# Moving the dequantization of feed-forward weights: no weight chunk beside the value projection and the first products, one chunk in every woven attention step

## Chip, cores, metric

One Trainium2 chip, one core of it. The metric is the device time of the core in microseconds (us). Engines: TensorE (PE in the profile, its weight loads PEld), VectorE (DVE), ScalarE (ACT), GpSimd (POOL), SyncE (SP, which here issues every DMA).

## What is computed

A decoder layer in float32: grouped-query attention with a sliding window of 64, then a feed-forward block whose weights are 4-bit codes, each followed by a residual add and a layer norm.

```python
q = (x @ wq.T)...; k = (x @ wk.T)...; v = (x @ wv.T)...      # x (8,256,512), 32 query heads, 8 kv heads, head size 128
s = q k^T * scale, masked to j <= i and i - j < 64; p = softmax(s); o = p v
x = layernorm(x + o @ wo.T)
Wg, Wu, Wd = dequant(codes, absmax)                          # NF4_CODE[q] * absmax of its block of 64
h = silu(x Wg^T) * (x Wu^T);  out = layernorm(x + h Wd^T)    # inner size 1792
```

## The kernel before

**Precision.** A float32 product is made of three passes on TensorE over a high and a low part. ACT makes a high part (a copy to float32r), DVE or POOL the low part (a subtraction). This holds for the inputs, the weights, the probabilities, the contexts and the dequantized weights.

**Stages.** (1) Values: 16 token tiles `j`, 24 matmuls each (L639), taken out of the banks by ACT and DVE (`take_v`) and stored by SP (`store_v`) from a ring of three buffers. (2) First products: 32 of the 280 products of the q/k projections (`product`, L659, six matmuls each). Seven products, slots 0 to 6, make a round; ACT keeps a copy of a bank after slots 0, 2 and 4, DVE combines banks after slots 1, 4 or 5, and 6, and product 3 of a round waits for the combination after slot 1. (3) Woven steps `n` = 0 to 63, one for each kv head and batch: scores, softmax, context and output projection, with four or five products placed among them in steps 0 to 56 ("places" 0 to 4). (4) Feed-forward: 28 steps `s`, 48 matmuls for gate and up (L795) and 24 for down (L814) in each.

**Chunks.** The feed-forward weights are dequantized in 84 chunks of 256 columns, beside the other work, and parked in HBM, from where `load_ffn` takes them. A chunk `f` passes through these hands, in this order:

- SP loads its codes (`load_codes`, L383), its scales (`load_absmax`, L390) and later stores its result (`park`, L396);
- ACT packs the codes to bytes (`pack`, L897), DVE takes four bits of them (`take_bits`, L1140), ACT makes eight tiles of candidate values (`pair_values`, L911), DVE merges these in three predicated copies (`merge`, L1154);
- POOL multiplies by the scales and splits into high and low part (`scale`, three instructions on L1387).

The chunks of stages 1 to 3 ("mid") have one buffer of each kind. So `pair_values(f)` waits for `take_bits(f)` and for `scale(f-1)`, `load_absmax(f)` for `scale(f-1)`, and `load_codes(f+1)` for `pack(f)`. In SP's program these three stand together, in `mid_chunk(f)`:

```python
def mid_chunk(f):
    if f > 0:
        park(f - 1)          # waits for scale(f-1)
        load_absmax(f)
    if f + 1 < MID:
        load_codes(f + 1)
```

Before, chunks 0 to 6 stand in value tiles 3, 5, ..., 15 (`V_CHUNK`), chunks 7 to 10 at products 4, 11, 18 and 25 (`R_CHUNK`), and 27 chunks in the even woven steps from 2 to 56 except 24 (`MID_STEPS`). The remaining 46 stand in feed-forward steps 0 to 21, two in most, three in steps 10 and 21.

**Order of the work.** Each engine runs a list written out by hand, strictly in order. Within woven step `n`, before:

- ACT: split of the probabilities of step n-1, `exps(n,0)`, place 0, first half of `pair_values`, `exps(n,1)`, place 1, second half, `split_context(n-1)`, place 2, splits of w_o, `split_qk(n+2)`, place 3, `pack(f+1)`, place 4.
- DVE: split of the probabilities, `softmax_max(n,1)`, `invert_sum(n,0)`, place 0, `add_y`, place 1, `invert_sum(n,1)`, `add_y`, `split_context(n-1)`, place 2, `softmax_max(n+1,0)`, place 3, `merge(f)`, `take_bits(f+1)`, place 4.
- POOL: `normalize(n,0)`, place 0, `normalize(n,1)`, places 1 and 2, splits of w_o, `split_qk(n+2)`, place 3, place 4, splits of w_o, `scale(f)`.
- PE: `scores(n,1)`, place 0, `project_out(n-2,0)`, place 1, `project_out(n-2,1)`, `context(n-1)`, place 2, `scores(n+1,0)`, place 3, `turn_probs(n)` (L694, waits for `normalize(n,1)`), place 4.
- SP: `load_qk(n+2)`, place 0, `mid_chunk(f)` ahead of place 1, place 2 with `load_v(n+1)`, places 3 and 4.

`after(p)` is what an engine does for product `p` at its place: on ACT copies (`s_sb`, `c_sb`) and one high part of a later weight, on DVE the combination and low parts, on POOL sums and low parts of weights, on SP stores and loads.

## Time and profile before

| | us |
|---|---|
| median of 3 runs (lowest, highest) | 1728.56 (1726.89, 1731.11) |
| profiled execution, its own time | 1730.29 |
| its span, first to last instruction | 1728.2 |

| engine | busy us | share |
|---|---|---|
| PE | 1600.1 | 93% |
| DVE | 1209.0 | 70% |
| POOL | 1032.2 | 60% |
| ACT | 999.6 | 58% |

PE is busy 93% of the span at a mean granted clock of 0.971. A busy share is an average over four stages with different limits. In the rows below, a timeline row gives start and duration in us, engine, line, operation and, in brackets, the idle time of the engine before it and what ended it.

### The profile page before, as it was taken

To read this page: it belongs to the slowest core of one execution; us is meant where nothing else is said; L and a number is where in the kernel's file an instruction comes from. 1 tells how busy PE (TensorE), PEld (TensorE's weight loads), DVE (VectorE), ACT (ScalarE), POOL (GpSimd) and SP (SyncE) were. 2 spreads that over 40 slices of the span, in tenths; PEclk is the share of its full clock that TensorE was granted. 3 is DMA by queue.
4 is the path that set the end of the run, shared out by engine and by line. 5 is a ranking of instruction groups with operands and counts; after the bars stand their busy time and mean duration, and the time that the engine had idled before them with its cause. 6 is when DMAs were issued, how large, how long until landed. Compare 5 with 4: busy or idle time off the path is not lost.

```text
span 1728.2 us, 25826 instructions
## 1 busy us (share of the span) xinstructions
PE 1600.1 (93%) x7792; PEld 1335.4 (77%) x7792; DVE 1209.0 (70%) x2731; ACT 999.6 (58%) x2952; POOL 1032.2 (60%) x1038
## 2 busy tenths in 40 slices
PE   8855799999999999999999999999999998999997
PEld 6644578788788778788788788788788886888885
DVE  6545478688778778787787877867767667577535
ACT  5534477676676676676676666656455444454312
POOL 2335677677777677777776776846035545454414
PEclk9988799999999999999999999999999999999998
DMA  8784454454554655565545545536132342323302
GB/s 283 246 292 156 144 186 150 144 167 145 165 160 141 197 174 151 155 220 191 156 140 172 164 138 161 160 116 220 52 117 82 122 138 70 131 76 136 113 1 97
DMA packets 169561, 260.51 MB, mean 151 GB/s; under 512 B 15056, under 2 KB 131920, under 8 KB 169424
## 3 DMA queue, kind: packets, MB, share of 16 engines
q1 hardware_dynamic: 169424, 258.86, 46.8%
q8 instruction: 64, 1.05, 0.2%
q14 instruction: 73, 0.60, 0.1%
HBM read 169.67 MB, written 89.13 MB: 150 GB/s over the span
## 4 chain that ended last, share of the span: by engine, by line
PE 71%; DVE 12%; DMA 5%; ACT 4%; issue 4%; POOL 2%; SPq 2%; DVEq 0%; ACTq 0%; POOLq 0%
PE ps L659 19%; PE ps L719 17%; PE ps L795 15%; PE ps L814 8%; PE ps L707 4%; DVE pair_value_mid L1154 3%; PE ps L674 3%; PE ps L694 2%; DVE probs L1169 2%; DMA code_sb_mid<-codes 1%; DMA qk_raw<-qk_scr 1%; PE ps L639 1%; DMA code_sb_late<-codes 1%; PE ps L676 1%; DVE c_sb L1086 1%
## 5 line engine op out<-in xcount | busy, mean ns | idle before, releaser
L659 PE MATMUL ps<-xc,wc 128*128 128x512 f32 x1680 | 458.3, 411 | 81.7 <-DVE c_sb L1086 56.0
L659 PEld LDWEIGHTS ps<-xc,wc 128*128 128x128 f32 x1680 | 307.8, 195 | 149.4 <-issue 67.4
L719 PE MATMUL ps<-wo_parts,o_parts 128*128 128x512 f32 x1536 | 370.5, 394 | 0.0
L719 PEld LDWEIGHTS ps<-wo_parts,o_parts 128*128 128x128 f32 x1536 | 291.6, 191 | 62.0
L795 PE MATMUL ps<-x_parts,ffn_w 128*128 128x512 f32 x1344 | 309.6, 389 | 0.0
L795 PEld LDWEIGHTS ps<-x_parts,ffn_w 128*128 128x128 f32 x1344 | 252.1, 188 | 52.3
L1387 POOL TENSOR_TENSOR hid<-hid_f,hid 128x512 fp32r<-128x512 f32 x56 | 101.5, 1831 | 270.6 <-ACT hid L825 270.6
L938 ACT ACTIVATE probs<-probs,neg_max 128x128 f32<-128x128 f32 x512 | 198.9, 397 | 101.8 <-DVE neg_max L1174 101.8
L1387 POOL TENSOR_TENSOR probs<-probs,row_inv 128x512 f32<-128x512 f32 x128 | 135.6, 1060 | 165.2 <-DVE row_inv L1180 164.2
L1086 DVE TENSOR_TENSOR acc<-ps,acc 128x512 f32<-128x512 f32 x240 | 158.7, 683 | 72.1 <-PE ps L719 63.8
L1387 POOL TENSOR_TENSOR q_parts<-qk_raw,q_parts 128x512 fp32r<-128x512 f32 x128 | 173.1, 1373 | 0.0
L814 PE MATMUL ps<-ffn_w,hid 128*128 128x512 f32 x672 | 158.5, 392 | 7.3 <-DVE acc L1086 7.3
L1154 DVE COPY_PREDICATED pair_value_late<-code_bits_late,pair_value_late 128x1024 f32<-128x1024 uint8 x138 | 156.8, 1136 | 7.9 <-ACT pair_value_late L911 4.8
L814 PEld LDWEIGHTS ps<-ffn_w,hid 128*128 128x128 f32 x672 | 127.0, 189 | 34.9 <-issue 7.3
L911 ACT ACTIVATE pair_value_late<-code_bits_late 128x256 f32<-128x256 uint8 x368 | 117.5, 405 | 49.1 <-POOL w_split_late L1387 46.6
L1154 DVE COPY_PREDICATED pair_value_mid<-code_bits_mid,pair_value_mid 128x1024 f32<-128x1024 uint8 (+2 forms) x114 | 134.3, 1178 | 2.6
L674 PE MATMUL ps<-k_parts,q_parts 128*128 128x256 f32 x512 | 126.5, 325 | 1.9 <-DVE row_max L1169 1.9
L1387 POOL TENSOR_TENSOR wc<-w_raw,wc 128x256 fp32r<-128x256 f32 x120 | 98.2, 821 | 46.8 <-ACT wc L825 46.6
L1051 ACT ACTIVATE silu_g<-ps 128x512 f32<-128x512 f32 x56 | 33.2, 594 | 159.6 <-PE ps L795 159.6
L1169 DVE CUSTOM_DVE_ANT_0 probs<-ps,probs 128x128 f32<-128x128 f32 x512 | 118.3, 287 | 4.4
L825 ACT ACTIVATE wc<-w_raw 128x256 fp32r<-128x256 f32 x200 | 81.9, 412 | 60.0 <-PE ps L659 58.7
L1086 DVE TENSOR_TENSOR c_sb<-ps,s_sb 128x512 f32<-128x512 f32 x120 | 81.9, 683 | 47.9 <-PE ps L659 30.5
(81 smaller groups left out, 2758.7 us busy)
## 6 DMA issues: line engine op xcount, KB each, us to landing
qk_scr<-c_sb SPq DMA_DIRECT2D x160, 256.0 KB, 3.0
qk_raw<-qk_scr SPq DMA_DIRECT2D x64, 640.0 KB, 4.8
v_parts<-v_scr SPq DMA_DIRECT2D x192, 128.0 KB, 2.6
ffn_w<-ffn_parts SPq DMA_DIRECT2D x21, 1024.0 KB, 8.6
w_raw<-w_units SPq DMA_DIRECT2D x40, 512.0 KB, 4.8
v_scr<-v_stage SPq DMA_DIRECT2D x32, 512.0 KB, 4.3
wo_raw<-w_o SPq DMA_DIRECT2D x32, 512.0 KB, 4.6
ffn_parts<-w_split_late SPq DMA_DIRECT2D x46, 256.0 KB, 2.8
```

Of the source, the lines that this page charges most:

```text
L659: mm = nc.tensor.matmul(to, wc[:, slot, s, k, :], xc[:, slot, m, k, :], start=(slot in (0, 1, 3) and k == 0 and n == 0), stop=(k == 1 and ...
L674: nc.tensor.matmul(score[:, j, :, :], q_parts[n % 2][:, HI, c, j, :], k_parts[n % 2][:, :, ws:ws + P], start=True, stop=False)
L719: mm = nc.tensor.matmul(Y[tt], o_parts[:, s, h, tt * P:(tt + 1) * P], wo_parts[:, (HQ * gq + h) % WO_RING, m, :], start=(h == 0 and k == 0 ...
L795: mm = nc.tensor.matmul(GU[2 * c + kind], w[:, st_, i, col:col + P], xp[tb // 2][:, mv, k, (tb % 2) * 512:(tb % 2) * 512 + 512], start=(k ...
L814: mm = nc.tensor.matmul(DOWN[tt], hid[(s - 1) % 2][:, st_, c, tt * P:(tt + 1) * P], w[:, mv, 4 + c, :], start=(c == 0 and n == 0), stop=(c ...
L825: return nc.scalar.activation(dst, src, ACT.Copy)
L911: pair = nc.scalar.activation(ck.buffer("pair")[:, k, :], ck.buffer("bits")[:, 0, :], ACT.Copy, bias=base, scale=slope)
L938: e = nc.scalar.activation(at_, at_, ACT.Exp, bias=neg_max[:, c, j:j + 1], scale=SCALE, accum_out=row_sum[:, c, j:j + 1])
L1086: return nc.vector.tensor_tensor(dst, a, b, ALU.add)
L1154: nc.vector.copy_predicated(view[:, :, 0, :], ck.buffer("bits")[:, level:level + 1, :].broadcast_to([P, 8 >> level, CW]), view[:, :, 1 << ...
L1169: m = nc.vector.tensor_tensor_reduce(out=tile, in0=score[:, j, 0, :], in1=tile, scale=1.0, scalar=-3.4e38, op0=ALU.add, op1=ALU.max, accum ...
L1387: return nc.gpsimd.tensor_tensor(dst, a, b, op)
```

## The change

It takes all chunks out of the value tiles and the first products, and gives a chunk to every busy woven step from 2 to 56 except 23, 24 and 25. Counted from the code this makes 52 mid chunks (21 in steps 2 to 22, 31 in steps 26 to 56) and leaves 32 to the feed-forward, one or two in each of its steps 0 to 21, never three; the change's own words say 51 and 33. Within a woven step it makes all eight tiles of `pair_values` in one run between place 0 and `exps(n,1)`, moves `pack(f+1)` up to stand right behind them, moves `merge(f)` and `take_bits(f+1)` on DVE from behind place 3 to behind place 1, ahead of `invert_sum(n,1)`, and moves `mid_chunk(f)` on SP from ahead of place 1 to ahead of place 0. POOL's `scale(f)` stays last in the step. The first `pack(0)` stands at product 14, the first `take_bits(0)` at product 16.

```diff
-V_CHUNK = {j_: f_ for f_, j_ in enumerate((3, 5, 7, 9, 11, 13, 15))}
-R_CHUNK = {p_: len(V_CHUNK) + f_ for f_, p_ in enumerate((4, 11, 18, 25))}
-FIRST_CHUNKS = len(V_CHUNK) + len(R_CHUNK)
-MID_STEPS = [n_ for n_ in range(2, STEPS) if busy(n_) and n_ % 2 == 0 and not min(SWITCH_STEPS) <= n_ <= max(SWITCH_STEPS) + 1]
+MID_STEPS = [n_ for n_ in range(2, STEPS) if busy(n_) and not min(SWITCH_STEPS) <= n_ <= max(SWITCH_STEPS) + 1]
+MID_CHUNK = {n_: f_ for f_, n_ in enumerate(MID_STEPS)}
+MID = len(MID_STEPS)
...
                 for place in PLACES:
-                    if place == 1:
+                    if place == 0:
                         if n in MID_STEPS:
                             mid_chunk(MID_CHUNK[n])
...
-            def pair_values(f, first, end):
+            def pair_values(f):
...
-                if first == 0:
-                    act.wait_ge(bits_ready, f + 1)
-                    if ck.before("pair"):
-                        act.wait_ge(w_split_ready, f - ck.before("pair") + 1)
+                act.wait_ge(bits_ready, f + 1)
+                if ck.before("pair"):
+                    act.wait_ge(w_split_ready, f - ck.before("pair") + 1)
-                for k in range(first, end):
+                for k in range(8):
...
                 placed(0)
                 if n in MID_STEPS:
-                    pair_values(MID_CHUNK[n], 0, 4)
+                    pair_values(MID_CHUNK[n])
+                    if MID_CHUNK[n] + 1 < MID:
+                        pack(MID_CHUNK[n] + 1)
                 if n < STEPS:
                     exps(n, 1)
                 placed(1)
-                if n in MID_STEPS:
-                    pair_values(MID_CHUNK[n], 4, 8)
...
                 placed(3)
-                if n in MID_STEPS[:-1]:
-                    pack(MID_CHUNK[n] + 1)
...
                 placed(1)
+                if n in MID_STEPS:
+                    f = MID_CHUNK[n]
+                    merge(f)
+                    if f + 1 < MID:
+                        take_bits(f + 1)
                 if n < STEPS:
                     invert_sum(n, 1)
...
                     placed(3)
-                    if n in MID_STEPS:
-                        f = MID_CHUNK[n]
-                        merge(f)
-                        if f + 1 < MID:
-                            take_bits(f + 1)
                     placed(4)
```

## Rows read from the trace of the kernel before

**Rows 1.** Stretches: length; busy us of PE, PEld, DVE, ACT, POOL; clock, DMA share, GB/s.

```profile
7.11:111.69 104.58, 94.52 (x385) 75.36 (x386) 61.44 (x87) 53.31 (x123) 40.50 (x39) 0.97 0.82 277
...
133.97:221.76 87.79, 61.59 (x223) 46.44 (x224) 46.98 (x81) 41.69 (x117) 60.00 (x67) 0.84 0.48 155
...
249.78:577.62 327.84, 317.22 (x1663) 269.58 (x1662) 256.38 (x680) 225.51 (x707) 241.27 (x249) 0.99 0.51 158
...
650.68:1149.83 499.15, 479.37 (x2497) 406.60 (x2496) 387.12 (x1024) 337.25 (x1055) 356.71 (x366) 0.99 0.52 161
...
1245.28:1715.56 470.28, 462.96 (x2049) 382.49 (x2047) 297.22 (x412) 204.66 (x544) 210.66 (x198) 0.99 0.28 94
```

**Rows 2.** Chain that ended last: gate and up of one feed-forward step, full clock.

```profile
1309.95 10.88 PE ps L795 x48
```

**Rows 3.** Timeline of ACT, value stage, round one chunk.

```profile
44.27 2.56 ACT L911 ACTIVATE pair_value_mid<-code_bits_mid 128x256 f32<-128x256 uint8 x8 [3.42 <-POOL w_split_mid L1387]
50.22 0.42 ACT L825 ACTIVATE code_u_mid<-code_sb_mid 128x256 uint8<-128x256 uint8 x1 [3.38 <-DMA code_sb_mid<-codes]
```

**Rows 4.** Timeline of POOL and SP at the same chunk: last of `scale`, then code load.

```profile
43.12 1.06 POOL L1387 TENSOR_TENSOR w_split_mid<-pair_value_mid,w_split_mid 128x256 fp32r<-128x256 f32 x1
...
46.59 0.59 SPq L383 DMA_DIRECT2D code_sb_mid<-codes  x1
```

**Rows 5.** Timeline of ACT and PE, end of the values.

```profile
118.91 0.42 ACT L825 ACTIVATE code_u_mid<-code_sb_mid 128x256 uint8<-128x256 uint8 x1 [10.59 <-DMA code_sb_mid<-codes]
...
133.97 2.90 PE L659 MATMUL ps<-xc,wc 128*128 128x512 f32 x6 [19.56 <-ACT s_sb L825]
```

**Rows 6.** Timeline of DVE and PE, third round of the first products.

```profile
167.11 3.82 DVE L1154 COPY_PREDICATED pair_value_mid<-code_bits_mid,pair_value_mid 128x1024 f32<-128x1024 uint8 x3
...
171.03 0.98 DVE L1140 TENSOR_TENSOR code_bits_mid<-code_u_mid,bit_of 128x256 int32<-128x256 int32 x1
...
172.76 5.46 PE L659 MATMUL ps<-xc,wc 128*128 128x512 f32 x12 [5.13 <-DVE c_sb L1086]
...
178.99 3.23 PE L659 MATMUL ps<-xc,wc 128*128 128x512 f32 x13 [0.78 <-ACT s_sb L825]
```

**Rows 7.** Timeline of PE, woven step 7, behind a merge in step 6.

```profile
319.65 2.90 PE L659 MATMUL ps<-xc,wc 128*128 128x512 f32 x6 [3.06 <-DVE c_sb L1086]
...
322.35 4.24 PE L719 MATMUL ps<-wo_parts,o_parts 128*128 128x512 f32 x12
```

**Rows 8.** Code loads in the woven steps: issue to landing, min/median/max.

```profile
DMA to landing us min/median/max: 2.6/3.7/5.4
```

**Rows 9.** Timeline of ACT, DVE and POOL: from `exps(n,1)` to `normalize(n,1)`.

```profile
306.33 0.39 ACT L938 ACTIVATE probs<-probs,neg_max 128x128 f32<-128x128 f32 x1
...
308.00 0.18 DVE L1180 RECIPROCAL row_inv<-row_sum 128x4 f32<-128x4 f32 x1 [1.54 <-ACT probs L938]
...
308.26 1.04 POOL L1387 TENSOR_TENSOR probs<-probs,row_inv 128x512 f32<-128x512 f32 x1 [0.80 <-DVE row_inv L1180]
```

**Rows 10.** POOL alone, `normalize(n,1)` to its list's end, steps 41 to 48.

```profile
1011.22:1028.29 17.07, 13.02 (x13) 1.00 0.28 85
sum 98.18, POOL 82.27; mean POOL 10.28
```

**Rows 11.** Timeline of POOL: `scale` at the end of step 48, first and last instruction.

```profile
1026.04 0.73 POOL L1387 TENSOR_TENSOR pair_value_mid<-pair_value_mid,absmax_sb_mid 128x256 f32<-128x256 f32 x1
...
1027.55 0.74 POOL L1387 TENSOR_TENSOR w_split_mid<-pair_value_mid,w_split_mid 128x256 fp32r<-128x256 f32 x1
```

**Rows 12.** Timeline of ACT in step 49: where `pair_values` would stand.

```profile
1023.57 0.42 ACT L825 ACTIVATE wc<-w_raw 128x256 fp32r<-128x256 f32 x1
```

**Rows 13.** Feed-forward step 10, three chunks: piece of the chain, ACT, PE.

```profile
1416.67 10.93 DMA code_sb_late<-codes
...
1427.62 0.42 ACT L825 ACTIVATE code_u_late<-code_sb_late 128x256 uint8<-128x256 uint8 x1 [5.79 <-DMA code_sb_late<-codes]
...
1441.57 7.21 PE L814 MATMUL ps<-ffn_w,hid 128*128 128x512 f32 x24 [6.50 <-DVE acc L1086]
```

More of the change, by code:

```diff
@@ L428, in load_xs @@
                 if slot == 0:
-                    sp.wait_ge(w_split_ready, FIRST_CHUNKS + sum(n < min(SWITCH_STEPS) for n in MID_STEPS))
+                    sp.wait_ge(w_split_ready, sum(n < min(SWITCH_STEPS) for n in MID_STEPS))
                 what = X_SECOND[slot]
@@ L897, in pack @@
                 copy(ck.buffer("u8")[:, :], low_bytes).then_inc(packed, 1)
-            def pair_values(f, first, end):
+            def pair_values(f):
                 ck = Chunk(f)
-                if first == 0:
-                    act.wait_ge(bits_ready, f + 1)
-                    if ck.before("pair"):
-                        act.wait_ge(w_split_ready, f - ck.before("pair") + 1)
-                    if FIRST_CHUNKS <= f < MID and MID_STEPS[f - FIRST_CHUNKS] > max(SWITCH_STEPS):
-                        act.wait_ge(xc_lo, 3 * SLOTS)
-                for k in range(first, end):
+                act.wait_ge(bits_ready, f + 1)
+                if ck.before("pair"):
+                    act.wait_ge(w_split_ready, f - ck.before("pair") + 1)
+                if f < MID and MID_STEPS[f] > max(SWITCH_STEPS):
+                    act.wait_ge(xc_lo, 3 * SLOTS)
+                for k in range(8):
                     base, slope = code_lines()[k]
@@ L912, in pair_values @@
                                                 bias=base, scale=slope)
-                if end == 8:
-                    pair.then_inc(pairs_ready, 1)
+                pair.then_inc(pairs_ready, 1)
             def split_qk(n):
@@ L975, in _ @@
                     split_xv(j + 2)
-                if j == 2:
-                    pack(0)
                 take_v(2 * j)
@@ L984, in _ @@
                         split_w(0, slot)
-                if j in V_CHUNK:
-                    pair_values(V_CHUNK[j], 0, 8)
-                    pack(V_CHUNK[j] + 1)
                 take_v(2 * j + 1)
@@ L992, in _ @@
                     split_wo(0, (12, 13, 22, 23).index(p))
-                if p in R_CHUNK:
-                    pair_values(R_CHUNK[p], 0, 4)
-                if p - 1 in R_CHUNK:
-                    pair_values(R_CHUNK[p - 1], 4, 8)
-                    pack(R_CHUNK[p - 1] + 1)
+                if p == 14:
+                    pack(0)
                 if p == SLOTS * rounds_of(0) + 6:
@@ L1055, in ffn @@
                         for f in chunks[c:c + 1]:
-                            pair_values(f, 0, 8)
+                            pair_values(f)
                             if f + 1 < CHUNKS:
@@ L1065, in ffn @@
                     for f in chunks[2:]:
-                        pair_values(f, 0, 8)
+                        pair_values(f)
                         if f + 1 < CHUNKS:
@@ L1241, in _ @@
                     split_xv(j + 2)
-                if j == 2:
-                    take_bits(0)
                 take_v(2 * j)
@@ L1251, in _ @@
                 take_v(2 * j + 1)
-                if j - 1 in V_CHUNK:
-                    merge(V_CHUNK[j - 1])
-                    take_bits(V_CHUNK[j - 1] + 1)
-            merge(V_CHUNK[TT - 1])
-            take_bits(V_CHUNK[TT - 1] + 1)
             for p in range(AHEAD):
                 after(p)
-                if p - 3 in R_CHUNK:
-                    merge(R_CHUNK[p - 3])
-                    take_bits(R_CHUNK[p - 3] + 1)
+                if p == 16:
+                    take_bits(0)
                 if p == AHEAD - 2:
@@ L1484, in _ @@
                             split_w(0, slot)
-                if j - 1 in V_CHUNK:
-                    scale(V_CHUNK[j - 1])
-            scale(V_CHUNK[TT - 1])
             for p in range(AHEAD):
@@ L1491, in _ @@
                     split_wo(0, (12, 13, 22, 23).index(p))
-                if p - 3 in R_CHUNK:
-                    scale(R_CHUNK[p - 3])
                 if p == SLOTS * rounds_of(0) + 6:
```

6 lines of the change are left out of this document (removed).

## The prediction

> **What bounds the kernel now.** I read the stretches first [rows 1], to see what share of each stage PE loses, then the timelines of the engines around each chunk. In the feed-forward 48 matmuls take 10.88 us, 0.227 us each, without a gap [rows 2]; that is PE's pace at the full clock, and 72 of them, a step, take 16.32. Against it:
>
> - Values: 384 matmuls x 0.227 = 87 us of work in a stretch of 104.6 us. The reader should see ACT stand still twice at a chunk, for POOL's `scale` of the chunk before and for the codes' DMA [rows 3].
> - Between values and products PE stands 19.6 us for a copy by ACT, which is late because a code load took ACT's time before it, 10.6 us of idleness [rows 5].
> - First products: PE is busy 61.6 of 87.8 us at a clock of 0.84. Product 3 of a round waits 5.1 us for a combination that stands behind `merge` and `take_bits` on DVE, and the 12 matmuls after it take 5.46 us where 2.72 is the full pace [rows 6].
> - Woven steps: 327.8 us for 20 steps and 499.2 us for 30, so 16.54 us a step. PE is busy 96% of it [rows 1]. PE bounds this stage; one step in eight loses some 3 us to a merge, and as much again to slower matmuls behind the gap [rows 7].
> - Feed-forward: 470.3 us where 28 x 16.32 = 457 would do, 3.5 of the difference being transposes.
>
> **What the change does, part by part.** The sum is made against the profiled execution, 1730.3 us; the median of the runs is 1.7 us lower.
>
> *Values.* Seven chunks go. The stalls of ACT at a chunk end, and PE should keep 24 x 0.227 = 5.44 us a tile. Of the 17.6 us above the work I leave 3 to the start-up, whose DMAs stay (a choice): 90 instead of 104.6 us, a gain of 14.5. Next is late: the stores of `v_stage`, behind eight large DMAs that stay in tile 13. I give them 4 of PE's 19.6 us; so product 2 starts near 97 + 3 + 4 = 104 instead of 134.0. Gain so far 30 us. Bounds: the stores cost nothing (34), or 12 us (22).
>
> *First products.* Four chunks go. What is left of the gaps of a round is 0.8 us before slot 5 [rows 6] and about 0.4 before slot 2: 7 x 1.36 + 1.2 = 10.7 us a round where it is 17.9 now (134.0 to 181.8 for 19 products is 47.8, and 19/7 x 10.7 = 29). Gain 19. From there to the first `turn_probs` at 221.8 us there are 40.0 us, of which the last chunk's merge and the slow matmuls are about 17; the q and k of the first two steps become late next, since their store, load and split now stand in a shorter stretch; I leave them 6 (a choice between 0 and 12). Gain 11. Together 60 us, bounds 50 and 65. `pack(0)` and `take_bits(0)` here cost 0.4 us on ACT and 1.0 on DVE, beside products; if not covered they cost that.
>
> *Feed-forward.* 46 chunks become 32, and no step has three. Every fourth step the codes' DMA lands some 11 us after issue, behind the loads of weights, and ACT stands for it; PE felt this in the step with three chunks, where it stood 6.5 us and then took 7.21 us for 24 matmuls instead of 5.44 [rows 13], 8.3 us together. The whole stage is 470.3 - 457 - 3.5 = 9.8 us over its pace. I count 9 us; bounds 0 and 10.
>
> *Woven steps: the work.* 26 further chunks, each with 4.4 to 4.9 us on DVE, 3 on ACT and 2.25 on POOL [rows 6, 3, 11]. DVE is busy 643.5 us in 50 steps, 12.9 a step, and gets 2.3 more: 15.2 of 16.5. Alone this would still fit. The stall of one step in eight goes, as the merge no longer stands ahead of that combination: up to 6 us in 8 steps.
>
> *Woven steps: the waits.* This decides. Let S be the end of `scale` of step n-1, the last thing in POOL's list. In step n, three things wait for it: `pair_values`, `park` on SP, and behind `park`, in SP's order, the scales and the codes of the next chunk. `pack(f+1)` waits for these codes, and now stands ahead of `exps(n,1)`. So the chain runs from S through the codes' landing to ACT's exponentials, DVE's `invert_sum(n,1)`, POOL's `normalize(n,1)`, and through the rest of POOL's list to the next S. Before, `pack` stood behind place 3 and chunks came every second step, so this chain had two steps of time; in the value stage, where `pack` stood right behind the pairs, the trace shows it waiting. The terms:
>
> - S to the issue of the code load, with `park` and two scale loads ahead of it: 46.59 - 44.18 = 2.4 us [rows 4].
> - Issue to landing: 3.7 us, from 2.6 to 5.4 in these steps [rows 8].
> - Start of `pack` to start of the exponentials: 0.3 us [rows 3]. These to DVE's reciprocal 1.67 us, to `normalize` 0.26 us [rows 9].
> - POOL's work from there to the end of its list: 82.3 us in eight steps, with four scales; four more, of 2.25 us each (1026.04 to 1028.29 [rows 11]), make 91.3, so 11.4 a step [rows 10]. The last of these stretches, with a chunk, is busy 13.0 us [rows 10].
> - POOL waiting inside its list for ACT, whose work behind the exponentials starts late too: I take 0.4 us; between 0 and 1.5.
>
> Sum: 2.4 + 3.7 + 0.3 + 1.7 + 0.3 + 11.4 + 0.4 = 20.2 us a step. PE needs 15.9 us of it (796.6 / 50 [rows 1]) and DVE 15.2, so neither ends it. That ACT gets there in time is shown by step 49: the last work ahead of the pairs is at 1023.6 [rows 12], while S is at 1028.3 even now, 4.7 us later [rows 11]. The early merge helps nothing, as POOL comes to `scale` when its own list allows. Between chunk steps there are 50 such intervals, the two first (2 to 3, 26 to 27) shorter by 2.6 each: 50 x 20.2 - 5 = 1005 us instead of 827, a loss of 178.
>
> Behind `pack` on ACT are queued `exps(n,1)`, `split_context`, `split_qk`; for these wait DVE, POOL and, at `turn_probs`, PE. Behind `park` on SP are stores of `c_sb` and the loads of v and weights, needed a step or more later; I cost them at nothing, and some 1 us a step if that cover is gone.
>
> Sum: 1730.3 - 60 - 9 + 178 = 1839; against the median 1838.
>
> Where the trace speaks of the codes' way (3.4 us of ACT's idleness behind the pairs [rows 3]), the Trainium skill's page "DMA: Bandwidth & Descriptors", under "Rules for kernel authors", says the same against this change: issue a transfer early, compute, and wait for it late. Here issue and wait stand 3 us apart, so by that rule nearly the whole fixed part of the transfer is exposed, and by the row it is. Its fit for a single transfer (2.0 us and the bytes at 436 GB/s, given for another way of issuing) would make 128 KB land in 2.3 us, as an estimate, and the total near 1768 us.
>
> **Rivals.**
>
> A, *faster, the chain is hidden.* Place: the wait of `pack` ahead of `exps(n,1)`. If S came before ACT's place 0, or the code load did not stand behind `park`, steps would go at PE's pace. The 6 us in eight steps would be won, 50 x 0.75 = 37, so 1730 - 69 - 37 = 1624 us. For it speak ACT's busy share of 68% and POOL's of 72% in these steps [rows 1]. Against it speaks the in-order queue of SP. The point from which it decides: the whole is slower than before once a step takes over (1730 + 5 - 1730 + 69 + 827) / 50 = 18.0 us, and the shortest chain that the rows allow, with a landing of 2.6 and no wait inside POOL's list, is 18.7. Chance 0.05.
>
> B, *faster, DVE bounds.* If POOL's list and the chain overlapped after all, DVE with 15.2 us of work a step and some 2 us of waits for ACT would set 17.2 us: 50 x 0.66 = 33 us lost, 1694 us in all. For it: DVE has the most added work. Against it: what its list does while it waits for pairs and codes is nothing, and POOL's list comes after. Chance 0.05.
>
> C, *slower still, PE's clock.* PE would stand 4 to 5 us in each step ahead of `turn_probs`. Rows show what follows such a gap: after 3.06 us of idleness 18 matmuls take 6.6 instead of 4.1 us [rows 7], and the products after gaps of 5 us run for 12 matmuls at the lower of the two levels (1.2 GHz) [rows 6], the stage at 0.84 of the clock. So PE's 15.9 us become some 18.4, still under 20.2, and my forecast holds this case at no cost; but where PE's late end delays ACT's place 0 past S, 1 to 2 us a step are added: 1915 us. Chance 0.10. The Trainium skill's page "TensorE: Matmul & The Clock Gate", under "HAM oscillation", tells of a kernel whose every tile begins at the low clock after a wait for a DMA; by it the gaps of each step would be paid a second time, which is this rival.
>
> D, *the change does less than it says.* The counts of chunks from the code are 52 and 32; a difference of one chunk is 4 us.
>
> **The numbers.** My forecast has 0.80, A and B 0.05 each, C 0.10. Predicted 1838 us. The chain's own bounds: 18.7 us (landing 2.6, no wait) gives 1765; with a landing of 5.4 it is 21.9, 1923. The first-products bounds add 10. The range 1765 to 1925 takes in my forecast and most of C and leaves out A and B. Faster by over 0.3% (about what a measurement of this kernel can tell from no change) has A and B, 0.10; the same 0.01; slower 0.89.
>
> **What the profile after would show.** Right: ACT's `pack` of mid chunks idle before it each step, ended by the codes' DMA; `turn_probs` waiting for POOL's probabilities; steps of about 20 us; `pair_values` released by `w_split`; product 2 starting near 104 us and the first `turn_probs` near 161; clock of the woven steps under 0.99; no gap of 6 us in the feed-forward. Wrong: `pack` without idle time ahead of it (A), DVE over 95% busy (B), PE over 95% busy at a clock under 0.85 (C), or values that still take 104 us.

## The result, and the profile after

The kernel after takes 1774.18 us (median of four runs, 1770.17 to 1776.44) where the kernel before takes 1729.49 (1726.89 to 1731.11): 1.0254 times as long, 95% interval 1.0231 to 1.0278. The profiled execution took 1776.44 us, its span 1774.4 at a mean clock of 0.959. It is slower, inside the range, but by 45 us where 110 were forecast.

Table, from the traces, of where the 46.1 us between the two profiled executions lie. T(n) is the start of `turn_probs(n)`, at which the stretches of [rows 1] end too.

| us | to T(2) | T(2) to T(22) | T(22) to T(26) | T(26) to T(56) | to the feed-forward | feed-forward and end |
|---|---|---|---|---|---|---|
| before | 249.8 | 327.8 | 73.1 | 499.2 | 95.4 | 483.0 |
| after | 192.2 | 376.8 | 69.8 | 569.6 | 92.3 | 473.7 |
| change | -57.6 | +49.0 | -3.3 | +70.4 | -3.1 | -9.3 |

The forecast had -60 up to T(2), +178 for the 50 woven steps together where +119.4 came, -9 for the feed-forward, and nothing for the two stretches of -3.

First the same stretches of the kernel after: length; busy us of PE, PEld, DVE, ACT, POOL; clock, DMA share, GB/s. They are the values, what lies between them and product 2, the products up to T(0), the 20 and the 30 woven steps, the feed-forward.

```profile
7.07:96.98 89.91, 89.91 (x385) 74.34 (x386) 44.84 (x68) 38.80 (x71) 30.30 (x27) 1.00 0.94 326
96.98:103.62 6.64, 2.74 (x13) 1.96 (x12) 2.01 (x3) 2.45 (x5) 0.00 (x0) 1.00 0.79 314
103.62:164.43 60.81, 53.47 (x222) 41.47 (x223) 24.76 (x63) 32.08 (x83) 41.58 (x49) 0.94 0.61 192
...
192.21:569.05 376.84, 333.50 (x1663) 280.58 (x1662) 268.34 (x715) 251.04 (x797) 251.81 (x280) 0.95 0.49 152
...
638.87:1208.48 569.61, 505.94 (x2497) 426.58 (x2496) 406.16 (x1084) 375.27 (x1189) 372.11 (x414) 0.93 0.49 155
...
1300.76:1761.47 460.71, 460.71 (x2049) 381.83 (x2047) 241.51 (x356) 165.51 (x418) 162.26 (x156) 1.00 0.23 80
```

Against [rows 1] the reader sees two stages repaired and one broken. In the values PE is busy without a hole, the clock of the first products rose from 0.84 to 0.94, and the feed-forward is one unbroken run of PE. But the 50 woven steps take (376.84 + 569.61) / 50 = 18.93 us each, where they took 16.54, and no engine is nearer to its limit in them: PE has fallen from 96% to (333.5 + 505.9) / 946.5 = 89% busy, DVE is at 71%, ACT at 66%, POOL at 66%. That is a loop of waits, not work.

The totals of the waits of these 30 steps name its links; columns: us in all, times, longest.

```profile
POOL probs L1360 <- DVE row_inv L1161: 171.7, 45, 9.1
ACT code_u_mid L818 <- DMA code_sb_mid<-codes: 70.3, 29, 6.0
PEld ps L687 <- POOL probs L1360: 37.3, 10, 5.4
```

And the timeline of step 49 shows it once round; columns as in [rows 3], from the last instruction of `scale` of step 48.

```profile
1072.57 0.74 POOL L1360 TENSOR_TENSOR w_split_mid<-pair_value_mid,w_split_mid 128x256 fp32r<-128x256 f32 x1
...
1073.40 2.56 ACT L903 ACTIVATE pair_value_mid<-code_bits_mid 128x256 f32<-128x256 uint8 x8 [0.85 <-issue]
...
1075.29 0.58 SPq L380 DMA_DIRECT2D code_sb_mid<-codes  x1
...
1075.99 2.59 DVE L1135 COPY_PREDICATED pair_value_mid<-code_bits_mid,pair_value_mid 128x1024 f32<-128x1024 uint8 x3 [0.57 <-ACT pair_value_mid L903]
...
1079.31 0.42 ACT L818 ACTIVATE code_u_mid<-code_sb_mid 128x256 uint8<-128x256 uint8 x1 [3.35 <-DMA code_sb_mid<-codes]
...
1081.30 0.18 DVE L1161 RECIPROCAL row_inv<-row_sum 128x4 f32<-128x4 f32 x1 [1.11 <-ACT probs L929]
...
1081.56 1.04 POOL L1360 TENSOR_TENSOR probs<-probs,row_inv 128x512 f32<-128x512 f32 x1 [7.02 <-DVE row_inv L1161]
...
1083.41 1.07 PE L687 MATMUL ps<-ident,probs 128*128 128x128 f32 x8 [2.32 <-DVE o_parts L1064]
```

`scale` ends at 1073.3; ACT starts the pairs at once. SP still has `park` and the scales to issue and comes to the codes at 1075.29. `pack` stands idle for them for 3.35 us, behind `pack` the exponentials, behind these DVE's reciprocal, and behind that POOL, idle for 7.02 us with the rest of its list and the next `scale` still to do. The merge of 2.59 us runs inside this idleness. PE's `turn_probs` comes last. It needs the probabilities and the low part of the contexts (`o_parts`); here the wait that ended last was the one for `o_parts`, which stands behind the same exponentials.

### The profile page after: what moved, and what is told of

Read it like the earlier page. It is cut to its first block, busy times and chain, and to the rows that moved or that the text cites. A ratio compares the mean times of both kernels' runs of the same rounds, so it can differ in the third digit from the quotient of the medians.

```text
span 1774.4 us, 25826 instructions
## 1 busy us (share of the span) xinstructions
PE 1627.3 (92%) x7792; PEld 1359.9 (77%) x7792; DVE 1139.2 (64%) x2731; ACT 996.0 (56%) x2952; POOL 974.6 (55%) x1038
## 4 chain that ended last, share of the span: by engine, by line
PE 44%; POOL 20%; DMA 9%; issue 9%; ACT 7%; DVE 6%; SPq 4%; ACTq 0%; POOLq 0%; DVEq 0%
PE ps L788 17%; PE ps L807 8%; PE ps L652 7%; DMA code_sb_mid<-codes 7%; PE ps L712 5%; POOL q_parts L1360 4%; ACT probs L929 3%; POOL w_split_mid L1360 3%; POOL wo_parts L1360 3%; SPq L387 3%; PE ps L632 2%; POOL wc L1360 2%; POOL w_tmp L1360 2%; PE ps L687 2%; POOL w_raw L1360 2%
## 5 line engine op out<-in xcount | busy, mean ns | idle before, releaser
L652 PE MATMUL ps<-xc,wc 128*128 128x512 f32 x1680 | 477.9, 426 | 53.5 <-ACT s_sb L818 27.7
L652 PEld LDWEIGHTS ps<-xc,wc 128*128 128x128 f32 x1680 | 322.0, 204 | 120.2 <-issue 40.7
L712 PE MATMUL ps<-wo_parts,o_parts 128*128 128x512 f32 x1536 | 366.2, 391 | 0.0
L1360 POOL TENSOR_TENSOR hid<-hid_f,hid 128x512 fp32r<-128x512 f32 x56 | 85.0, 1539 | 315.9 <-ACT hid L818 315.9
L1135 DVE COPY_PREDICATED pair_value_mid<-code_bits_mid,pair_value_mid 128x1024 f32<-128x1024 uint8 x156 | 137.3, 880 | 67.6 <-ACT pair_value_mid L903 63.3
L903 ACT ACTIVATE pair_value_mid<-code_bits_mid 128x256 f32<-128x256 uint8 x416 | 133.2, 404 | 66.6 <-POOL w_split_mid L1360 38.7
L667 PE MATMUL ps<-k_parts,q_parts 128*128 128x256 f32 x512 | 132.3, 336 | 9.7 <-DVE row_max L1150 9.6
L687 PE MATMUL ps<-ident,probs 128*128 128x128 f32 x512 | 81.1, 311 | 58.7 <-DVE o_parts L1064 58.7
L687 PEld LDWEIGHTS ps<-ident,probs 128*128 128x128 f32 x512 | 69.6, 161 | 75.8 <-POOL probs L1360 63.8
L1067 DVE TENSOR_TENSOR c_sb<-ps,s_sb 128x512 f32<-128x512 f32 x120 | 82.3, 685 | 65.9 <-PE ps L652 56.8
L667 PEld LDWEIGHTS ps<-k_parts,q_parts 128*128 128x128 f32 x512 | 102.3, 200 | 20.0 <-POOL q_parts L1360 8.1
```

The source lines that it names most:

```text
L652: mm = nc.tensor.matmul(to, wc[:, slot, s, k, :], xc[:, slot, m, k, :], start=(slot in (0, 1, 3) and k == 0 and n == 0), stop=(k == 1 and ...
L667: nc.tensor.matmul(score[:, j, :, :], q_parts[n % 2][:, HI, c, j, :], k_parts[n % 2][:, :, ws:ws + P], start=True, stop=False)
L687: mm = nc.tensor.transpose(turn_bank(n, bp)[:, at_:at_ + P], probs[n % 2][:, c, j * P:(j + 1) * P], ident[:, :])
L712: mm = nc.tensor.matmul(Y[tt], o_parts[:, s, h, tt * P:(tt + 1) * P], wo_parts[:, (HQ * gq + h) % WO_RING, m, :], start=(h == 0 and k == 0 ...
L903: pair = nc.scalar.activation(ck.buffer("pair")[:, k, :], ck.buffer("bits")[:, 0, :], ACT.Copy, bias=base, scale=slope)
L1067: return nc.vector.tensor_tensor(dst, a, b, ALU.add)
```

## The experiments

In the steps below, S is the end of POOL's `scale` of one step, N the start of `normalize(n,1)` of the next. A step of the loop is S to N, plus POOL's list from N to the next S. "A step" without more is the mean over the 50 of the table.

### Is it the loop? e1_pack_late and e7_split_absmax

The first takes the code load's wait out of the loop: `pack(f+1)` and `take_bits(f+1)` go back behind place 3; all else stays. (`take_bits` needs what `pack` makes, so the two move together.)

```diff
                     pair_values(MID_CHUNK[n])
-                    if MID_CHUNK[n] + 1 < MID:
-                        pack(MID_CHUNK[n] + 1)
...
                 placed(3)
+                if n in MID_STEPS[:-1]:
+                    pack(MID_CHUNK[n] + 1)
...
                     merge(f)
-                    if f + 1 < MID:
-                        take_bits(f + 1)
...
                     placed(3)
+                    if n in MID_STEPS and MID_CHUNK[n] + 1 < MID:
+                        take_bits(MID_CHUNK[n] + 1)
```

> Changed kernel, only pack(f+1) on ACT and take_bits(f+1) on DVE put back behind place 3; still a chunk in every step, pairs in one run, early merge. Theory (a step's length is a loop: end of scale, code load behind park, pack, exponentials, normalize, rest of POOL's list, scale): the 5.0 us from scale to pack shrink to the pairs' 2.6, so scale to normalize falls from 7.7 to about 4.7 us, the loop to some 16 us, and PE's own pace of 16 to 16.5 us takes over: about 1655 us (1635 to 1690). Rival (the doubled density of chunk work on DVE, ACT and POOL sets the step): stays within 10 us of 1774.

Measured: 1677.33 us, 0.9697 [0.9669, 0.9725] of before. A step takes 16.95 us; the 20 and the 30 steps, same columns as above:

```profile
191.87:532.44 340.57, 320.71 (x1663) 271.88 (x1662) 276.88 (x716) 252.91 (x799) 254.72 (x280) 0.98 0.54 167
600.43:1107.20 506.77, 478.20 (x2498) 405.54 (x2497) 417.73 (x1085) 377.30 (x1190) 376.60 (x413) 0.99 0.55 174
```

With `pack` and `take_bits` behind place 3, the change would gain 52 us instead of losing 45; so the wait of `pack`, in its place ahead of `exps(n,1)`, is worth 97 us.

The second makes the loop longer by a known dose: the scales, which SP issues between `park` and the codes, come in four transfers instead of two.

```diff
-                for half in range(2):
-                    sp.dma_start(ck.buffer("absmax")[64 * half:64 * half + 64, :],
...
+                rows = 32 if f < MID else 64
+                for part in range(P // rows):
+                    sp.dma_start(ck.buffer("absmax")[rows * part:rows * part + rows, :],
...
```

> Changed kernel, but the scales of a mid chunk are loaded by four transfers of 32 partitions instead of two of 64, the same bytes; that puts two more DMA issues (some 1.3 us) on SP between park and the code load. Theory (each step's length is the loop through the code load): every step but those paced by something else gets 1.3 us longer, so 40 to 70 us more than 1774: 1815 to 1845. Rival (the code load has slack, something else sets the step): within 10 us of 1774.

Measured: 1790.24 us, 1.0347 [1.0278, 1.0416]; 16 us more than the kernel after, under the 1815 to 1845 expected. The dose was smaller than meant. S to the issue of the codes grew by 0.77 us, but the codes then land sooner:

```profile
DMA to landing us min/median/max: 2.0/2.2/5.1
```

against these of the kernel after, same view (code loads of the woven steps):

```profile
DMA to landing us min/median/max: 2.4/2.6/5.9
```

On the mean the landing is shorter by 0.42, and S to N longer by 0.33 us. The interval S to S grew by 0.29 (18.98 to 19.27). What is added to this path comes out of the step nearly one to one (0.29 for 0.33), as a loop has it; an ordinary hidden wait would have swallowed it. Why the codes land sooner here is open.

### Which way through SP? e2_codes_first, e3_scale_early, e12_scale_and_sp_early

In e2, `mid_chunk` issues the codes ahead of `park` and the scales, so they no longer wait for `scale`.

```diff
             def mid_chunk(f):
+                if f + 1 < MID:
+                    load_codes(f + 1)
                 if f > 0:
                     park(f - 1)
                     load_absmax(f)
-                if f + 1 < MID:
-                    load_codes(f + 1)
```

> Changed kernel, only SP's order within mid_chunk turned round: load_codes(f+1) ahead of park(f-1) and load_absmax(f), so the codes no longer stand behind the wait for scale. Theory (loop through the code load): pack finds its codes, scale to normalize about 5.0 us instead of 7.7, loop 16.3 us, total about 1665 us (1640 to 1700). Rival (density of work): within 10 us of 1774. Rival (what holds ACT is the pairs' own wait for scale, not the codes): above 1730.

Measured: 1725.76 us, 0.9977 [0.9962, 0.9993]. It gains 48 us over the kernel after, half of what e1 does, and misses the 1640 to 1700 expected: a step still takes 17.82 us. The codes are now issued 3.1 us ahead of S on the mean instead of 2.0 behind it, but they also take longer to land (4.9 us on the mean instead of 3.0), and in 14 of 49 steps `pack` still waits for them. Twelve of these are the steps with n mod 8 = 1 or 5; in them SP had just waited 4.2 to 5.3 us to issue the load of w_o, until POOL's `split_wo` was through. So `park` was not the only thing ahead of the code load.

In e3, POOL does `scale` right behind `normalize(n,1)` instead of last.

```diff
                 normalize(n, 1)
+                if n in MID_STEPS:
+                    scale(MID_CHUNK[n])
                 placed(1)
...
                     split_wo(gq, 1)
-                if n in MID_STEPS:
-                    scale(MID_CHUNK[n])
```

> Changed kernel, only POOL's scale(f) moved from the end of the step's list to right behind normalize(n,1). Theory (loop through the rest of POOL's list): the loop is then 7.7 us to normalize, 1.05 for it and 2.3 for scale, 11 us, and no longer bounds; PE's pace returns, about 1650 us (1630 to 1690), although pack may still wait some us for its codes. Rival (density of work, or ACT's wait for the codes by itself): 1750 or more.

Measured: 1775.64 us, 1.0265 [1.0231, 1.03], the same as the kernel after. This expectation failed. S now comes early, the pairs no longer wait, and nothing is gained. SP's timeline beside step 49 says why:

```profile
1067.25 0.35 SPq L479 DMA_DIRECT2D wo_raw<-w_o  x1
1067.64 0.43 SPq L463 DMA_DIRECT2D qk_raw<-qk_scr  x1
1068.12 0.57 SPq L393 DMA_DIRECT2D ffn_parts<-w_split_mid  x1
1068.73 1.42 SPq L387 DMA_DIRECT2D absmax_sb_mid<-absmax  x2
1070.19 0.67 SPq L380 DMA_DIRECT2D code_sb_mid<-codes  x1
```

`scale` had ended at 1058.8, but SP comes to `park` only at 1068.12, behind `load_qk(n+2)` and, in this step, the load of w_o ahead of it, which had to wait until POOL's `split_wo` ended at 1067.22. ACT's `pack` starts at 1075.55, after 5.33 us of idleness for the codes. What SP waits for, over the 30 steps from T(26) (us in all, times, longest):

```profile
SPq L463 <- POOL q_parts L1360: 134.7, 23, 13.5
...
SPq L479 <- POOL wo_parts L1360: 44.3, 7, 6.8
```

In 23 of the 30 steps its load of q and k waits until POOL's `split_qk(n+1)` is through with the buffer, and in 7 the load of w_o ahead of it waits for `split_wo`. In POOL's list these stand nearly as late as `scale` did. So a second edge leads from POOL's list to SP and the codes, almost as long as the first. In e12 `mid_chunk` also goes ahead of `load_qk(n+2)`, though not of the load of w_o, which SP issues at the end of the step before:

```diff
             for n in range(STEPS):
+                if n in MID_STEPS:
+                    mid_chunk(MID_CHUNK[n])
...
                 if n + 2 < STEPS:
                     load_qk(n + 2)
```

> The experiment with the early scale (1776 us) and one edit more: mid_chunk on SP stands ahead of load_qk(n+2). Pack stays ahead of exps(n,1). Theory (the early scale alone won nothing because the code load then waited on SP behind load_qk(n+2), which waits for POOL's split_qk(n+1): the same loop through POOL's list by another edge): both edges are gone, the codes are there when pack comes, steps of 16.5 to 17 us, 1650 to 1690 us. Rival (ACT's pack ahead of the exponentials costs by itself, or the scales or DVE bound): above 1740.

Measured: 1702.07 us, 0.9839 [0.9818, 0.9859]; a step of 17.42 us. The second edge is there and is worth 73.6 us against e3. The time lies above the 1650 to 1690 expected, and a step is 0.47 us longer than in e1. `pack` still waits for its codes in 19 of 49 steps. In 12 of them (n mod 8 = 1 or 5) SP had just stood 5.2 to 6.8 us at the load of w_o, which is still ahead of `mid_chunk`; in the other seven (3 mod 8) a wait of some 2 us at the store of `c_sb` is the last one ahead of the codes. Of SP's waits in the 30 steps, the one at the load of w_o (us in all, times, longest):

```profile
SPq L479 <- POOL wo_parts L1359: 52.2, 9, 6.8
```

An order with `mid_chunk` ahead of this load too wasn't tried.

### What does the place of the merge do? e4_merge_late, e5_old_order, e11_before_merge_early

The prediction costed the early merge at nothing. In e4 the merge and `take_bits` go back behind place 3 on DVE, `pack` stays early.

```diff
                 placed(1)
-                if n in MID_STEPS:
-                    f = MID_CHUNK[n]
-                    merge(f)
-                    if f + 1 < MID:
-                        take_bits(f + 1)
...
                     placed(3)
+                    if n in MID_STEPS:
+                        f = MID_CHUNK[n]
+                        merge(f)
+                        if f + 1 < MID:
+                            take_bits(f + 1)
```

> Changed kernel, only merge(f) and take_bits(f+1) put back behind place 3 on DVE; pack stays early. Theory (loop, and POOL's instructions get longer where DVE's predicated copies run beside them, which the early merge avoids as it runs while POOL waits): POOL's busy time from normalize to the end of scale rises from 10.5 to about 11.4 us, mean of the 1024-column predicated copies rises toward 1.6 us; the 4.3 us that one step in eight loses between exponentials and normalize goes; total 1780 to 1815 us. Rival (the place of the merge does not matter to POOL): the 26 us of those steps are won, 1750 us.

Measured: 1840.66 us, 1.0641 [1.061, 1.0672], 66.5 us slower than the kernel after and more than the 1780 to 1815 expected. A step takes 20.18 us. The three copies of a merge, by shape: count, busy us, mean ns. The kernel after:

```profile
L1135 DVE COPY_PREDICATED pair_value_mid<-code_bits_mid,pair_value_mid 128x1024 f32<-128x1024 uint8 x52 | 72.4, 1393 | 64.0 <-ACT pair_value_mid L903 63.3 <-PE ps L652 0.7
...
L1135 DVE COPY_PREDICATED pair_value_mid<-code_bits_mid,pair_value_mid 128x512 f32<-128x512 uint8 x52 | 41.4, 796 | 1.8
...
L1135 DVE COPY_PREDICATED pair_value_mid<-code_bits_mid,pair_value_mid 128x256 f32<-128x256 uint8 x52 | 23.4, 451 | 1.8
```

The same in e4:

```profile
L1135 DVE COPY_PREDICATED pair_value_mid<-code_bits_mid,pair_value_mid 128x1024 f32<-128x1024 uint8 x52 | 94.9, 1826 | 0.0
...
L1135 DVE COPY_PREDICATED pair_value_mid<-code_bits_mid,pair_value_mid 128x512 f32<-128x512 uint8 x52 | 71.6, 1377 | 1.8
...
L1135 DVE COPY_PREDICATED pair_value_mid<-code_bits_mid,pair_value_mid 128x256 f32<-128x256 uint8 x52 | 45.6, 878 | 1.8
```

Early they take 1393 + 796 + 451 = 2640 ns, late 4081. POOL's instructions beside them stretch too. Timeline of e4, POOL and DVE, two steps, the first with the merge beside the splits of q, the second with it beside those of w_o:

```profile
1071.27 3.62 POOL L1360 TENSOR_TENSOR q_parts<-qk_raw,q_parts 128x512 fp32r<-128x512 f32 x2
...
1072.49 3.86 DVE L1135 COPY_PREDICATED pair_value_mid<-code_bits_mid,pair_value_mid 128x1024 f32<-128x1024 uint8 x3
...
1092.23 2.53 POOL L1360 TENSOR_TENSOR q_parts<-qk_raw,q_parts 128x512 fp32r<-128x512 f32 x2
...
1094.98 4.50 DVE L1135 COPY_PREDICATED pair_value_mid<-code_bits_mid,pair_value_mid 128x1024 f32<-128x1024 uint8 x3
...
1095.61 2.39 POOL L1360 TENSOR_TENSOR wo_parts<-wo_raw,wo_parts 128x512 fp32r<-128x512 f32 x1
```

The two splits of q take 3.62 us with the merge beside them and 2.53 without; one split of w_o 2.39, and 1.29 in the kernel after (at 1069.81), where no merge is beside it. Sorted over the whole trace: of the 52 widest copies of the kernel after 45 have no instruction of POOL beside them and take 1335 ns on the mean; in e4 42 of 52 lie wholly beside POOL's instructions and take 1870. POOL waits for `normalize` just when the merge stands early, and works when it stands late. POOL's list is the longest term of the loop, so this reaches the step: POOL is busy for 12.11 us of its list in e4 and for 10.49 in the kernel after. Eight such stretches of each, POOL alone, `normalize(n,1)` to the end of the list; the kernel after, then e4 (the last of the eight, and their sum):

```profile
1059.40:1073.32 13.92, 11.23 (x13) 0.75 0.25 77
sum 91.13, POOL 85.00; mean POOL 10.62
```

```profile
1108.64:1122.93 14.29, 13.01 (x13) 0.77 0.25 79
sum 105.09, POOL 98.05; mean POOL 12.26
```

e5 has the kernel after's 52 and 32 chunks, but inside the step the whole order of the kernel before: pairs in two halves, `pack`, merge and `take_bits` behind place 3, `mid_chunk` ahead of place 1.

```diff
-                    pair_values(MID_CHUNK[n])
-                    if MID_CHUNK[n] + 1 < MID:
-                        pack(MID_CHUNK[n] + 1)
+                    pair_values(MID_CHUNK[n], 0, 4)
...
                 placed(1)
+                if n in MID_STEPS:
+                    pair_values(MID_CHUNK[n], 4, 8)
...
```

> Changed kernel with the chunks where the change puts them (52, one in every busy woven step, none before), but with the order within a step as before: pairs in two halves, pack behind place 3, merge and take_bits behind place 3, mid_chunk ahead of place 1. Theory (loop through pack): scale to normalize is only half of the pairs and the exponentials, 3.3 us, plus a POOL list of 13 us with the late merge beside it, 16.3 us; DVE with some 15 us of work and its waits then counts as much: steps of 16.5 to 17.5 us, 1660 to 1710 us in all. Rival (density of chunk work is what costs): within 15 us of 1774.

Measured: 1765.31 us, 1.0203 [1.0139, 1.0267]; a miss, and where the rival, the density of chunk work, was put. But e1 and e8 have the same density and take 16.95 and 16.60 us a step, so density alone is not what costs. The codes' landing is out of the loop (S to N is 4.48 us instead of 7.70), but a step still takes 18.51: POOL is busy for 12.16 us of its list and waits inside it, 14.08 in all, and DVE is busy for 15.2 a step instead of 13.5. So with a late merge POOL's list closes a loop with the pairs alone. e1 also has `pack` late and takes 16.95 us a step; it differs from e5 by the early merge, the pairs in one run and the earlier `mid_chunk`. These are worth 88 us together, and which of them is worth what is not separated here; POOL's list, busy for 10.67 us in e1 and 12.16 in e5, is the part that e4 ties to the merge.

e11 asks the same of the kernel before, where chunks come every second step: pairs in one run, merge behind place 1, nothing else.

```diff
-                    pair_values(MID_CHUNK[n], 0, 4)
+                    pair_values(MID_CHUNK[n], 0, 8)
...
                 placed(1)
+                if n in MID_STEPS:
+                    merge(MID_CHUNK[n])
                 if n < STEPS:
                     invert_sum(n, 1)
...
```

> The kernel before (chunks in its first stages and in even woven steps, pack and take_bits behind place 3), with one part of the change alone: all eight pairs in one run ahead of exps(n,1), and merge behind place 1 on DVE. Theory (predicated copies and POOL's instructions lengthen one another; behind place 1 POOL is idle): mean of the 1024-column copies falls from 1.60 to 1.35 us, the 5 us that one step in eight loses behind the merge go, 16.54 us a step become 16.0: 1700 to 1712 us. Rival (the place of the merge matters only through the loop, which is not closed here): 1725 to 1735.

Measured: 1694.86 us, 0.979 [0.977, 0.981]. The pairs in one run and the early merge, which needs them, are together worth 2% to the kernel before, more than the 1700 to 1712 us expected: its steps fall from 16.54 to 15.94 us, of which PE is busy for 15.7. The stalls behind late merges in the woven steps [rows 7] go; those among the first products [rows 6] stay, as no chunk there was moved. The widest copies fall from 1602 to 1507 ns, not to the 1350 expected:

```profile
L1152 DVE COPY_PREDICATED pair_value_mid<-code_bits_mid,pair_value_mid 128x1024 f32<-128x1024 uint8 x38 | 57.3, 1507 | 13.6 <-ACT pair_value_mid L911 13.6
```

### How many chunks, and where? e6_every_second, e8_pack_late_scale_early, e9_skip7, e10_skip6

e6 keeps the new order, but gives chunks to even steps only: 27 there, 57 in the feed-forward.

```diff
-MID_STEPS = [n_ for n_ in range(2, STEPS) if busy(n_) and not min(SWITCH_STEPS) <= n_ <= max(SWITCH_STEPS) + 1]
+MID_STEPS = [n_ for n_ in range(2, STEPS) if busy(n_) and n_ % 2 == 0 and not min(SWITCH_STEPS) <= n_ <= max(SWITCH_STEPS) + 1]
```

> Changed kernel with the change's order within a step, but chunks in even woven steps alone (27), so 57 in the feed-forward. Theory (loop): scale has two steps of time until the next pairs, so the woven steps fall to PE's pace, 16.0 to 16.4 us; the first stages keep their gain of 57 us; the feed-forward loses 10 to 35 us against the changed kernel with two or three chunks a step. Total 1650 to 1700 us. Rival (the order itself, pack ahead of exponentials, costs in each chunk step whether or not the loop closes): woven steps stay over 17 us.

Measured: 1694.71 us, 0.9795 [0.973, 0.986]. With two steps of time for each round of the chain, a woven step takes 16.13 us though `pack` stands where it did and still waits for its codes in 17 of its 27 places, by 0.2 to 2.8 us: the loop only bites at one chunk a step. Most of what it saves in the woven steps, 140 us, is kept; the feed-forward takes back 60, more than the 10 to 35 expected: 520.6 us instead of 460.7. The waits of the whole execution show on PE

```profile
PE ps L807 <- DVE acc L1067: 44.6, 13, 9.1
```

which is the stall of [rows 13], thirteen times over, since 13 of its steps now hold three chunks (57 in 22 steps).

e8 is e1 and e3 together: `pack` late and `scale` early.

> Changed kernel with pack and take_bits behind place 3 (as in the first experiment, 1677 us) and also scale right behind normalize(n,1). In the experiment with the early scale alone the code load moved to a wait behind load_qk(n+2) on SP, and nothing was won; here pack is off the path, so by the theory neither scale nor the codes bound any step: steps of 16.0 to 16.5 us, 1640 to 1665 us. Rival (the 16.9 us a step of the first experiment are DVE's and PE's own, not the wait for scale): 1670 to 1685.

Measured: 1660.89 us, 0.96 [0.9521, 0.9678]. `scale` early gains 16 us here (its two runs lie 7 us apart), where it gained nothing in e3. That fits the wait of the pairs for `scale` as what was left of the loop once the codes are out of the way. A step takes 16.60 us. The last two are e8 with one step in eight left without a chunk: e9 those with n mod 8 = 7 (46 chunks, 38 left), e10 those with 6 (45 and 39).

```diff
-MID_STEPS = [n_ for n_ in range(2, STEPS) if busy(n_) and not min(SWITCH_STEPS) <= n_ <= max(SWITCH_STEPS) + 1]
+MID_STEPS = [n_ for n_ in range(2, STEPS) if busy(n_) and n_ % 8 != 6 and not min(SWITCH_STEPS) <= n_ <= max(SWITCH_STEPS) + 1]
```

> The fastest kernel so far (pack and take_bits behind place 3, scale behind normalize(n,1), 1661 us), without a chunk in steps 7, 15, ... 55, where DVE's merge stands behind a weight split that waits for ACT; 46 mid chunks, 38 in the feed-forward, two a step at most. Theory: the steps around those lose their extra 3 us or more, feed-forward unchanged at 461 us: 1630 to 1655 us. Rival (those stalls belong to POOL's longer list at step 46, not to the chunk at 47): no change from 1661.

> As the one without chunks in steps 7, 15, ..., but leaving out 6, 14, ..., 54 instead (45 mid chunks, 39 in the feed-forward). If the stalls come from the chunk at step 6 and POOL's list behind it, this one is the faster of the two: 1630 to 1650 us; if they come from DVE's late merge at step 7, it stays at 1650 to 1660.

Measured: 1647.75 us, 0.9528 [0.95, 0.9556], and 1635.28 us, 0.9453 [0.9433, 0.9472]. e10 is the fastest kernel of the study. Its woven steps take 16.12 us and PE is busy for 98% of the first 20:

```profile
192.00:513.00 321.00, 313.99 (x1662) 267.55 (x1661) 271.82 (x707) 245.15 (x771) 257.89 (x274) 1.00 0.57 172
```

It keeps what the change won outside the woven steps, 58 us before T(0) and 9.5 in the feed-forward, which at 39 chunks still has no step with three, and its 50 steps are together 21 us shorter than before. That leaving out 6 is better than 7 speaks, by what was written down ahead of e10, for POOL's longer list behind the chunk at step 6; in steps 7 mod 8 DVE and ACT are knotted (below), which would have spoken for 7. Since e10 also has one chunk less in the woven steps, it isn't settled.

## Why the prediction was right, and where it failed

**Values, first products, feed-forward: right.** The first `turn_probs` starts at 164.4 us (161 forecast), -57.6 us up to T(2) against -60, and the feed-forward -9.6 against -9. Product 2 starts where it was put, 103.60 against 104, and waits for ACT's copy, which is late behind the stores of `v_stage`, as forecast:

```profile
102.37 0.60 ACT L818 ACTIVATE v_stage<-ps 128x512 fp32r<-128x512 f32 x1 [3.16 <-DMA v_scr<-v_stage]
...
103.60 2.79 PE L652 MATMUL ps<-xc,wc 128*128 128x512 f32 x8 [3.90 <-ACT s_sb L818]
```

The 3 and 6 us left at the two ends were choices; that their sum came out within 3 us is partly luck. Two gains of 3 us each, in steps 22 to 26 and from step 56 on, were not forecast. The counts of 52 and 32 hold (x52 above). Two small slips of the forecast change nothing: the woven steps get 25 further chunks (52 less 27), not 26, and 47.8 us for 19 products are 17.6 a round, not 17.9.

**The mechanism: right.** The chain from `scale` over SP, the codes, `pack`, the exponentials and POOL's list bounds the step. e1 opens it and the step falls to 16.95 us; e7 lengthens it and the step follows one to one. It was incomplete: e3 and e12 show a second edge of nearly the same length from POOL to SP, by `split_qk(n+1)` (or `split_wo`) and `load_qk(n+2)`, which the prediction doesn't name. It changed no number, but the obvious repair (`scale` earlier) fails by it.

**The size: wrong.** The loop was put at 20.2 us and is 18.98, on the mean of 49 intervals from one `scale` to the next with a chunk in both steps; 50 steps cost 119 us instead of 178. By terms:

| us a step | forecast | after | e4 (merge late) |
|---|---|---|---|
| S to issue of the codes | 2.4 | 1.99 | 2.00 |
| issue to landing | 3.7 | 2.99 | 2.88 |
| landing, over `pack`, to exponentials | 0.3 | 0.35 | 0.35 |
| exponentials to `normalize` | 1.97 | 2.37 | 2.05 |
| S to N, their sum | 8.37 | 7.70 | 7.27 |
| POOL busy in its list | 11.4 | 10.49 | 12.11 |
| POOL waiting in its list | 0.4 | 0.79 | 0.85 |
| S to S | 20.2 | 18.98 | 20.24 |

By these terms a step was put 1.2 us too long: 0.9 in POOL's list and 0.7 in S to N, less 0.4 for POOL's waits, which I had too small. That makes 61 of the 64 us by which 1838 missed.

The step that failed is the sentence "The early merge helps nothing, as POOL comes to `scale` when its own list allows". It does come when its list allows, but the list itself gets shorter when the merge no longer runs beside it. The 82.3 us of [rows 10] were taken from a kernel whose merges are late, and held what these cost POOL; moved early, the merges leave 10.49 us of the list, where e4 has 12.11. By e4 the early merge is worth 1.6 us of POOL's list, 1.25 of the step and 66 us of the whole. With the merge late the forecast would have been 3 us off (1838 against 1840.7), though not for good reasons only: there the list is 0.7 us and its waits 0.45 longer than I took them, and S to N 1.1 shorter.

The second cause is in S to N. The code loads land 2.6 us after issue in the median, 3.0 on the mean; the 3.7 of [rows 8] was measured in the kernel before, where chunks came every second step and SP's order was another; which of this makes the difference no run shows (e6, with chunks every second step and the order of the kernel after, has 3.6). And SP issues the codes 2.0 us behind S, not 2.4. Together that is 1.1 us a step too much. Against it goes a term that I had too small: the exponentials' way to `normalize` takes 1.9 us in most steps but 6.2 in steps 7, 15, 31, 39 and 47. There DVE's low part at place 1 waits for an ACT copy that stands behind `exps(n,1)`, and the merge and the reciprocal stand behind that. DVE in step 47 of the kernel after:

```profile
1037.32 0.43 DVE L1064 TENSOR_TENSOR wc<-w_raw,wc 128x256 fp32r<-128x256 f32 x1 [5.45 <-ACT wc L818]
...
1037.66 2.64 DVE L1135 COPY_PREDICATED pair_value_mid<-code_bits_mid,pair_value_mid 128x1024 f32<-128x1024 uint8 x3
...
1040.75 0.17 DVE L1161 RECIPROCAL row_inv<-row_sum 128x4 f32<-128x4 f32 x1
```

So a merge "moved early" is early only where nothing ahead of it waits for what comes late. The forecast had the merge's order on DVE but not this wait.

**The rivals.** A (no stall) fell: in the 30 steps from T(26) `pack` waits for its codes 29 times. B (DVE bounds) fell: DVE is busy for 13.5 us of 18.9. The 15.2 of the forecast came only where the merge is late (15.2 in e4 and in e5). C (the clock) came in part: the woven steps run at 0.95 and 0.93 of the clock instead of 0.99, and after the gaps of 3.6 us PE is at its lower level:

```profile
1061.85 2.90 PE L652 MATMUL ps<-xc,wc 128*128 128x512 f32 x6 [3.56 <-DVE c_sb L1067]
```

where six take 1.55 at the full clock. PE's busy time rises from 15.9 to 839.4 / 50 = 16.8 us a step and stays below the loop, as the forecast held it. Whether PE's later ends are part of the 0.4 us that POOL's waits came out longer was not tried. The rule of the Trainium skill's page "DMA: Bandwidth & Descriptors", "Rules for kernel authors" (issue early, wait late), which spoke against this change, is borne out: e1 waits later for the same load and gains 97 us. The estimate from its fit, 2.3 us a landing, is nearer to the measured 2.6 than the 3.7 that I took. As an estimate it gave 1768 us for the whole, near the measured 1774, but this is partly luck: the landing has only 50 x (3.7 - 2.99) = 35 of the missing 64 us, and POOL's list, of which the rule says nothing, 45; the other terms together take some 20 back.

## What to carry to other kernels

When a chain of waits goes once round for every unit of work, count it as a loop: what is on it costs one to one, and a unit every second step may be free where one in every step is not. A wait for a transfer belongs as far behind its issue as the list allows, and behind, not ahead of, the work that others wait for. Where an order of another engine changes, don't take the busy time of the longest list as given: sort its instructions by what runs beside them first.

## What the runs showed of the hardware that was not expected

DVE's predicated copies and POOL's elementwise instructions slow each other when they run side by side. The copy of 1024 columns takes 1335 ns alone (45 in the kernel after) and 1870 beside POOL (42 in e4). POOL's subtraction of 256 columns takes 740 ns alone and 1451 where a merge covers it (100 and 12 in the kernel before). The Trainium skill's page "GPSIMD Engine Reference", section "Specifications", says that POOL's interfaces to SBUF are shared with VectorE, with contention for DVE instructions in certain modes or with two SBUF inputs; the merge's copies read two tiles of SBUF, the mask and the values, and the trace agrees, with the numbers above.

A load of 128 KB landed 2.2 us after issue in the median in e7, 2.6 in the kernel after and 3.7 in the kernel before; what makes the difference was only seen, not tried by itself.
